# Group-wise routing with early full tiles in the second FFN, row scatters in pairs inside the recurrence, spaced row scatters behind it

### What does this kernel compute?

```python
def ffn(x):                       # 8 experts, F = 512; each token goes to one
    probs = softmax(x @ Wr)
    e = argmax(probs)
    return max(probs) * (gelu(x @ W1[e] + b1[e]) @ W2[e] + b2[e])

def attn(x):                      # D = 128, N = 32
    xa, z = split(x @ in_w.T + in_b)
    xc = silu(conv4(xa))
    for t in range(512):          # state s: 8 x 128 x 32
        s = clip(s * A + b_t * x_t, -10, 10)
        y_t = sum(c_t * s, -1)
    h = (y * silu(z)) @ out_w.T + out_b + x
    return layernorm(h) * ln_w + ln_b

x = x + 0.5 * ffn(layernorm(x))
x = x + attn(layernorm(x))
x = x + 0.5 * ffn(layernorm(x))
```

### What was edited?

The second FFN's routing is done group by group by a new class `Ranker`. Each expert has a region of DRAM rows; a token's row there is the number of tokens of that expert in earlier groups, plus its rank in its own group. A row holds the normalized token, the token, its gate and its number (258 floats), and T.x and T.xn become parts of one tile of rows. Groups 0 and 1 are ranked by VectorE between the steps of the recurrence, and GpSimd scatters their rows, two tiles at a time. `finish_attention`, `route` and `experts` behind the recurrence become one block, `tail`: tiles that the first two groups fill (9), then those that the third fills (8), then the rest, padded (22), are computed in this order, and between them the last group is normalized and ranked. SyncE loads a tile's 128 rows with a plain DMA; for the first 17 tiles it also loads the up weights and biases by DMA, for the others VectorE copies them; the down weights are read from the table in place. GpSimd scatters the results. The rows of groups 2 and 3 are scattered in threes, with a clearing of a 128 x 1024 scrap of SBUF between them.

```diff
+GATE_AT, TOKEN_AT, ROW = 2 * D, 2 * D + 1, 2 * D + 2
+SETS = ((0, 9), (9, 17), (17, USED))
+RANK_OPS, TABLE_OPS = 15, 16
+class Ranker:
...
+    def rank(self, dve, g, op, scores, inner, totals, counts_ready, scores_ready):
+        dve.wait_ge(chain, first + op) if first + op else None
+        if op == 0:
+            dve.wait_ge(*scores_ready)
+            made = dve.tensor_reduce(best, scores, AX.X, ALU.max)
...
+        elif op == 5:
+            dve.wait_ge(*counts_ready)
+            made = dve.tensor_tensor_scan(self.upto[:].rearrange("p e j -> p (e j)"), self.carry[:].rearrange("p e j -> p (e j)"), totals, 0.0, ALU.mult, ALU.add)
...
+        else:
+            made = dve.tensor_scalar(T.row[:, TIME_GROUPS[g], GATE_AT], self.total[:], 0.5, None, ALU.mult)
+    def scatter(self, pool, g, landed, tiles):
+        for n in tiles:
+            j = TIME_GROUPS[g].start + n * (L // P)
+            pool.indirect_dma_start(self.T.region, bass.IndirectOffsetOnAxis(ap=self.to[:, g, n:n + 1], axis=0), self.T.row[:, j, :],
+                                    None).then_inc(landed, 16)
+    def table(self, dve, n, op):
...
 def scan(nc, T):
...
+                    if k % 4 == 2 and k >= 10:
+                        scatter(k, 0)
+                    if k % 4 == 3 and k >= 11:
+                        scatter(k, 4)
...
+                    for g in range(2):
+                        for lo, hi, start in ((0, 5, (4 * g + 8) * CH + 12), (5, RANK_OPS, (4 * g + 9) * CH + 7)):
+                            if lo <= t - start + lo < hi:
+                                T.ranker.rank(dve, g, t - start + lo, T.logits[:], T.ranker.counted[:, 0:E * GT], T.ranker.counted[:, E * GT:],
+                                              (side_taken, side_no["counts", g] + 1), (side_taken, side_no["logits", g] + 1))
+                    start = 14 * CH + 8
+                    if 0 <= t - start < TABLE_OPS:
+                        T.ranker.table(dve, 0, t - start)
...
+def tail(nc, T, to):
+        OUTS, AHEAD, XT = 14, 8, 4
+        EARLY = SETS[2][0]
...
+            def _(pe):
...
+                def stages(first, end):
+                    for i in range(first, end):
+                        if i + 2 < USED:
+                            turn_in(i + 2)
+                        go_up(i)
+                        if i >= 1:
+                            go_down(i - 1)
...
+            def _(dve):
+                def take_weights(i):
+                    e = dve.value_load(T.tile_expert[0:1, i:i + 1], min_val=0, max_val=E - 1)
+                    dve.wait_ge(out_made, i - AHEAD + 1)
+                    dve.tensor_copy(weights[i % AHEAD][:], table[:, bass.ds(e * WROW, W2_AT)]).then_inc(w_made, 1)
...
+                rank(2, 0, 5)
+                take_x(0)
+                add(0)
+                take_x(1)
+                add(1)
+                H.root(dve)
+                steps(0, 1)
+                dve.wait_ge(H.chain, H.ROOT_OPS)
+                H.normalize_dve(dve, range(4, GT))
+                rank(2, 5, RANK_OPS)
+                steps(1, 2)
+                expand(0)
+                steps(2, 3)
+                expand(1)
+                steps(3, 4)
+                N.root(dve)
+                dve.wait_ge(N.chain, N.ROOT_OPS)
+                N.normalize_dve(dve, range(4))
+                steps(4, 5)
+                table_of(1)
+                steps(5, 7)
+                rank(3, 0, 5)
+                steps(7, 8)
+                rank(3, 5, RANK_OPS)
+                steps(8, 9)
+                table_of(2)
+                steps(9, EARLY - 2)
+                dve.wait_ge(K.chain, TABLED[2] - 2)
+                steps(EARLY - 2, USED)
+                give_out(USED - 2)
+                give_out(USED - 1)
...
+            def _(pool):
+                def scatter_apart(g):
+                    pool.wait_ge(K.chain, RANKED[g])
+                    for n, tiles in enumerate((range(3), range(3, 6), range(6, GT))):
+                        if n:
+                            pool.memset(idle[:, 2 * (g - 2) + n - 1, :], 0.0).then_inc(idled, 1)
+                        K.scatter(pool, g, T.scattered[g - 1], tiles)
+
+                scatter_apart(2)
+                give(0, 5)
+                pool.wait_ge(N.dve_normed, 4)
+                pool.wait_ge(N.act_normed, 4)
+                scatter_apart(3)
+                give(5, USED)
...
+            def _(sp):
+                def load(first, end):
+                    for i in range(first, end):
+                        if i >= AHEAD:
+                            sp.wait_ge(out_made, i - AHEAD + 1)
+                        if i >= OUTS:
+                            sp.wait_ge(stored[i % OUTS], 16 * (i // OUTS))
+                        at = sp.value_load(K.tile_row[0:1, i:i + 1], min_val=0, max_val=(RANKS * E + SPARE - 1) * P)
+                        sp.dma_start(rows[i % OUTS][:], T.region[bass.ds(at, P), :]).then_inc(loaded[i % AHEAD], 16)
+                        if i < EARLY:
+                            e = sp.value_load(T.tile_expert[0:1, i:i + 1], min_val=0, max_val=E - 1)
+                            sp.dma_start(weights[i % AHEAD][:], table[:, bass.ds(e * WROW, W2_AT)]).then_inc(loaded[i % AHEAD], 16)
+
+                sp.wait_ge(K.chain, TABLED[0])
+                sp.wait_ge(T.scattered[0], 16 * 2 * GT)
+                load(*SETS[0])
+                sp.wait_ge(K.chain, TABLED[1])
+                sp.wait_ge(T.scattered[1], 16 * GT)
+                load(*SETS[1])
+                sp.wait_ge(K.chain, TABLED[2] - 2)
+                for e in range(E):
+                    at = sp.value_load(K.pad_row[0:1, e:e + 1], min_val=e * RANKS * P, max_val=e * RANKS * P + TOK)
+                    sp.dma_start(T.region[bass.ds(at, P), :], T.pad[:]).then_inc(T.padded, 16)
+                sp.wait_ge(T.padded, 16 * (SPARE + E))
+                sp.wait_ge(T.scattered[2], 16 * GT)
+                load(*SETS[2])
```

More of the change, by code:

```diff
@@ L99, in build @@
         T.xa = sb("xa", [P, BATCH, L + 4])
-        T.give_to = sb("give_to", [P, TILES], U32)
-        T.tokens = [dram(f"tokens{n}", [TOK, TROW[n]]) for n in range(2)]
+        T.tokens = dram("tokens", [TOK, D])
+        T.region = dram("region", [(RANKS * E + SPARE) * P, ROW])
         T.ffn_out = dram("ffn_out", [USED * P, D])
@@ L238, in store_tokens @@
             sp.wait_ge(self.act_normed, (g + 1) * len(self.ACT_SHARE))
-            sp.dma_start(rows[:, group, :], T.xn[:, group, :]).then_inc(T.tokens_out[ffn], 16)
+            sp.dma_start(rows[:, group, :], T.xn[:, group, :]).then_inc(T.tokens_out, 16)
 def first_normalization(nc, T, a):
@@ L554, in _ @@
                 then(dve.tensor_scalar(T.tile_expert[:], tile_e[:], float(E - 1), None, ALU.min))
-                if not scatter:
-                    then(dve.tensor_copy(T.slot_of[:], best[:]))
+                then(dve.tensor_copy(T.slot_of[:], best[:]))
                 dve.wait_ge(low_used, NT)
@@ L560, in _, with experts @@
                 then(dve.tensor_copy(T.take_from[:], took[:]))
[L561 to L571, removed]
+def experts(nc, T):
+    tokens, tokens_out, to = T.tokens, T.tokens_out, T.ffn_out
     STAGES = TILES // RING
@@ L575, in sb @@
         def sb(name, shape, dt=F32):
-            return ctx.enter_context(nc.sbuf_tensor(tag + name, shape, dt))
+            return ctx.enter_context(nc.sbuf_tensor("e_" + name, shape, dt))
         loaded, stored = T.rows_loaded, T.outs_stored
-        in_place = lambda r: 16 * len(range(r, USED, RING))
-        before = lambda r: ffn * in_place(r)
         turned, x_made, w_made, up_made, h_made, down_made, out_made, sum_made = T.expert_sems
-        rows = [sb(f"rows{r}", [P, TROW[ffn]]) for r in range(RING)]
-        sums = [sb(f"sums{r}", [P, D]) for r in range(2)]
+        rows = [sb(f"rows{r}", [P, D]) for r in range(RING)]
         outs = [sb(f"outs{r}", [P, D]) for r in range(RING)]
@@ L673, in give_out @@
                         dve.wait_ge(stored[r], s * 16)
[L674 to L683, removed]
+                    dve.tensor_tensor(outs[r][:], down[r % 2][:, 0:D], weights[r % AHEAD][:, B2_AT:B2_AT + D],
+                                      ALU.add).then_inc(out_made, 1)
                 def stage(s, first, second, last):
@@ L707, in gather @@
                                             bass.IndirectOffsetOnAxis(ap=T.take_from[:, i:i + 1], axis=0)).then_inc(loaded[i % RING], 16)
[L709 to L724, removed]
+                pool.wait_ge(tokens_out, 16 * GROUPS)
+                for i in range(USED):
+                    gather(i, turned)
             @block.sync
@@ L729, in _ @@
                     sp.sem_clear(used)
[L730 to L736, removed]
+                for n in range(USED):
+                    sp.wait_ge(out_made, n + 1)
+                    sp.dma_start(to[n * P:(n + 1) * P, :], outs[n % RING][:]).then_inc(stored[n % RING], 16)
 def by_channel(T):
@@ L760, in __init__, with gather @@
```

(171 more changed lines are left out.)

373 lines of the change are left out of this document (285 added, 88 removed).

### Where does the old version spend its time?

How to read it: one execution, slowest core, us unless ns; L and a number is a source line. 1 busy time by engine, 2 the same in 40 slices (tenths; PEclk the granted TensorE clock), 3 DMA queues, 4 the chain that set the end, 5 groups by cost and what they waited for, 6 DMA issues and landing times. The chain is left out here.

```text
span 765.5 us, 17192 instructions
## 1 busy us (share of the span) xinstructions
PE 679.7 (89%) x5813; PEld 514.8 (67%) x5813; DVE 620.5 (81%) x2787; ACT 278.2 (36%) x973; POOL 308.8 (40%) x340
## 2 busy tenths in 40 slices
PE   8757999479999999999999999999999875977774
PEld 7747999456566667666666666676655665976663
DVE  6585676239999999999999999999999567765562
ACT  3313566244221114634334533324241231444342
POOL 0037760473342263234542441122140004787775
PEclk9677999789899999999999999999995776799997
DMA  9702331110000000000320000300000321322221
GB/s 278 203 14 60 80 77 41 44 28 2 1 1 3 5 25 2 2 2 2 63 23 1 2 1 3 56 2 1 1 2 1 56 55 13 80 60 67 67 71 29
DMA packets 40423, 29.16 MB, mean 38 GB/s; under 512 B 9037, under 2 KB 36401, under 8 KB 40336
## 3 DMA queue, kind: packets, MB, share of 16 engines
q1 hardware_dynamic: 34464, 16.13, 9.4%
q0 software_dynamic: 5392, 11.90, 6.2%
q10 hardware_dynamic: 480, 0.04, 0.0%
HBM read 17.08 MB, written 11.42 MB: 37 GB/s over the span
## 5 line engine op out<-in xcount | busy, mean ns | idle before, releaser
L1344 DVE CUSTOM_DVE_ANT_0 sc_state<-sc_scaled,bank 128x128 f32<-128x128 f32 x1024 | 246.5, 282 | 16.6 <-PE bank L1008 15.5
L1336 DVE TENSOR_TENSOR sc_scaled<-sc_state,bank 128x128 f32<-128x128 f32 x1024 | 243.9, 279 | 0.0
L1008 PE MATMUL bank<-sc_xd,sc_wb 32*128 32x256 f32 x1024 | 187.0, 418 | 5.6 <-DVE sc_state L1344 5.2
L1008 PEld LDWEIGHTS bank<-sc_xd,sc_wb 32*128 32x128 f32 x1024 | 111.8, 190 | 71.9 <-issue 44.3
L649 ACT ACTIVATE e_hidden<-bank,e_weights 128x128 f32<-128x128 f32 x312 | 89.3, 369 | 97.8 <-PE bank L615 97.8
L706 POOL DMA_INDIRECT e_rows<-tokens,take_from x78 | 85.1, 1091 | 36.2 <-issue 17.7
L664 DVE COPY e_weights<-tables 128x1156 f32 x78 | 63.0, 808 | 35.3 <-issue 35.2
L615 PE MATMUL bank<-e_xt,e_weights 128*128 128x128 f32 x624 | 86.1, 283 | 0.0
L1023 PE MATMUL bank<-sc_state,sc_cm 128*32 128x128 f32 x2048 | 85.3, 286 | 0.0
L624 PE MATMUL bank<-e_weights,e_hidden 128*128 128x128 f32 x624 | 84.3, 279 | 0.7 <-ACT e_hidden L649 0.7
L1006 PE MATMUL bank<-in_t,ident 128*128 128x256 f32 x256 | 82.3, 404 | 0.6
(11 more groups left out here) (243 smaller groups left out, 798.5 us busy)
## 6 DMA issues: line engine op xcount, KB each, us to landing
tokens<-xn SPq DMA_DIRECT2D x8, 512.0 KB, 7.1
ffn_out<-e_outs SPq DMA_DIRECT2D x39, 64.0 KB, 1.5
x<-L_attn_x SPq DMA_DIRECT2D x4, 512.0 KB, 6.4
tables<-L_ffn_W SPq DMA_DIRECT2D x1, 2048.0 KB, 8.9
tables<-L_ffn_W SPq DMA_DIRECT2D x8, 256.0 KB, 7.4
tokens<-x SPq DMA_DIRECT2D x4, 512.0 KB
e_rows<-tokens,take_from POOLq DMA_INDIRECT x78, 2.8
out<-e_outs,give_to POOLq DMA_INDIRECT x39, 2.6
```

What stands on the lines that cost most here:

```text
L1008: last = pe.matmul(u_bank[pair % 4][:, h * 256:(h + 1) * 256], wb[rows, m, h, a, :], xd[rows, m, :, :].rearrange("p i d -> p (i d)"), star ...
L1336: dve.tensor_tensor(scaled[:, h, :], state[:, old, h, :], decay[:, h, :], ALU.mult).then_inc(steps, 1)
L1344: dve._custom_dve(ADD_CLIP, out=state[:, new, h, :], in0=scaled[:, h, :], in1=u_bank[pair % 4][:, at:at + D], s0=10.0, s1=-10.0).then_inc( ...
```

### How long did it take before?

| | |
|---|---|
| median of 3 runs | 771.61 us (767.1 to 772.24) |
| profiled execution | 767.35 us, span 765.5 us |
| VectorE busy, 270 to 400 us (recurrence) | 129.72 of 130 us |
| 611.00 to 765.50 us: PE, VectorE, GpSimd busy | 110.66, 92.85, 94.60 of 154.5 us |
| granted PE clock, 634 to 658 and 658 to 763 us | 0.64 and 0.97 |
| bytes moved, first slice of 19 us and 658 to 763 us | 278 and 63 GB/s |

### What did the forecast say?

GpSimd was taken to bound the expert stage before; after, VectorE the first nine tiles and TensorE the other 30. Behind the recurrence 125 us against 162, plus 8 us in it: net -29 to -39, likeliest 734 us, range 716 to 752.

### What happened to the run time?

The edit saved 3.8% of the run time.

The kernel takes 739.47 us (median of 10 runs, 735.19 to 743.76) against 767.47 us before (ten runs; the three of the table ahead gave 771.61): the ratio is 0.9621, with a 95% interval of 0.9589 to 0.9653, so 28 us less. The profiled execution has a span of 741.3 us against 765.5 us. The busy time by stretch shows where these 24.2 us come from. First the kernel before: the recurrence, the 50 us behind it without tiles, the expert stage. (Columns: stretch, length, then busy us and instructions of PE, PE's weight load, VectorE, ScalarE and GpSimd, then granted clock, DMA share, GB/s.)

The account below looks back on a forecast made before the run.

Parts of the forecast that it names:

- The 2.85 us a tile forecast for GpSimd: Expert stage before the change: a gather (1079 ns) and a scatter (1177 ns), each with 0.30 us of issue, set the pace.
- TensorE's step: Second FFN: TensorE needs 2.14 us a tile for turning, up and down, and sets the pace of the later tiles.
- Start-up: Behind the recurrence in the changed kernel, before tiles are computed: about 8 us.
- The first nine tiles: Right behind the recurrence: VectorE carries 0.95 us a tile, 25 us of small operations and 12 of wide ones, about 45 us.
- The other 30: Tiles after the first nine: they go at TensorE's 2.14 us each, 64 us in all.
- The end: Last scatter and drain of the second FFN: about 8 us.
- The sum of the forecast: Behind the recurrence 125 us against 162 before, with 8 us more inside the recurrence.
- The 39 us at the other end: Larger end of the forecast net gain, -29 to -39 us, depending on whether the last group's scatters hold tile 17 up.
- the 734 us called likeliest: Whole kernel: likeliest time 734 us, with a range of 716 to 752.
- The hold-up of tile 17: Second FFN: the last group's scatters may hold tile 17 up or not; net gain 29 to 39 us accordingly.
- 46 small operations: Added to a VectorE that is full in the recurrence: 46 x 0.17 = 8 us.
- The strongest rival, early loads at 63 GB/s: Early tiles' loads: 7.3 us a tile, 125 us for 17, kernel about 800 us; held unlikely, slower by over 1%: 0.03.

### Why was the prediction right, and where its terms were not?

The main cause of the 28 us is the tile's pace: with GpSimd's gather of rows replaced by a plain load from SyncE in the kernel before, the sorting so left out and nothing else changed, the time fell from 765.7 to 739.1 us, 26.6 us. The early start is second: the change with every tile held back until the last group was routed took 753.9 us, 14.4 us more than the 739.5 us of the change. Two losses take about as much as the second gives: a longer recurrence and the pad stores, which fill the unused slots of the last tiles.

- That GpSimd, with a gather and a scatter a tile, sets the pace of the expert stage before was right, and so was TensorE's pace after, for the last 24 tiles (busy 47.95 of 47.98 us). Before, GpSimd was busy 85.07 of the stage's 114.5 us, and its idle time was its own issue but for 3.0 us; after, it waits for VectorE. The 2.85 us a tile forecast for GpSimd fits the stage (112.6 us for 39 tiles, 2.9 each) as a mean of two things: where the chain runs on GpSimd alone, gather and scatter with two issue gaps take 2.6 us (0.98 + 1.02 + 2 x 0.30), and seven times the chain waits 2.8 to 3.9 us for a gather and its rows. The run with plain loads took both away, so it does not tell the two apart.
- TensorE's step was mis-sized: 2.14 us a tile was one tile's chain of turn, up and down, while in a full pipeline at full clock turning adds 0.11 us and not 0.33, and the trace repeats every 1.90 us.
- The Trainium skill, "DMA: Bandwidth & Descriptors", section "SWDGE vs HWDGE vs iDMA", says that descriptors of a DMA from GpSimd are computed in software on it, those of SyncE by hardware. The trace fits: 1079 ns of GpSimd for a gather, and 0.35 us of SyncE for a load of a tile's rows, 1.1 us with the read of its row number.
- Behind the recurrence's last gated columns (at 617.8 us in the change) 125 us were forecast and 123.5 measured, but that nearness is luck: the parts differ and cancel. Start-up took 9.3 us, not 8. The first nine tiles took 34.4 us, not 45. The other 30 took 71.5 us, not 64: six at 2.7 us, a wait of 7.3 us, and 24 at 2.0 us. The end took 8.3 us, as forecast.
- For the first nine tiles VectorE was to set the pace, full for 45 us. It was not full: it was busy 26.1 of the 34.4 us, as part of its routing falls ahead of tile 0 and behind tile 9. TensorE was busy 27.3 us at a granted clock of 0.78, and 4.9 of its 7.1 idle us were waits for VectorE. From 627 to 635 us it ran at 0.50, the lower of its two levels (1.2 GHz), after waits of 1.9 and 2.2 us for weights. So no one engine set the pace of these tiles, and the forecast had no term for the clock.
- The sum of the forecast, 125 against 162 us and 8 us more in the recurrence, gives 29 us less, or 738.4 us from the 767.35 of the profiled run. The 39 us at the other end, and with it the 734 us called likeliest, come from no term of that sum: holding tile 17 up can only take from the gain.
- The hold-up of tile 17 was named, with the wrong cause: the last group's row scatters. They are issued by 672.7 us; the wait ends at 685.0 us behind eight pad stores that SyncE issues one by one in 8.7 us, with the last one's landing (1.86 us) and the load (2.07 us) behind them. With the pads stored at the start of the recurrence the kernel took 731.3 us, 8.2 us less, and TensorE no longer waited for rows; behind the recurrence that was 5.6 us. Without the clearings between the scatters it took 737.1 us, the same ratio as the change (0.9625 and 0.9621), so no cost of the scatters' spacing shows.
- The Trainium skill, "Trainium Kernel Development and Optimization", section "Key Constraints", says that the DMAs of all issuing engines run on the same 16 DMA engines and interleave, and that issuing from several engines at once saves only their issue time. In this gap the issue time was the larger part, 8.7 us on SyncE, with the DMA engines busy 0.45 of it; spreading the stores over several engines was not tried.
- The recurrence was to grow by 8 us for 46 small operations. VectorE's busy time in it grew by 8.1 us (425.47 to 433.53), as forecast, but its length by 12.8 us in the profiled run (442.1 to 454.9). The rest is VectorE's idle time, most of it for TensorE's input products (19.3 us against 15.5), and it goes with the granted clock. With the pads stored early the same steps took 450.0 us at a mean clock of 0.96, with no early tiles 451.8 us at 0.95, and in the change 454.9 us at 0.94. In the change TensorE ran at 0.50 for the last 31 us of the recurrence, after being busy 29.2 of 30 us at 1.00 ahead of it, and VectorE was busy only 26.3 of these 31 us. So about 8 us are the change's, and the other 5 the clock's in that run; the forecast had no term for them.
- The strongest rival, early loads at 63 GB/s, did not come: the stretch of the first nine tiles moved 177 GB/s and the six behind 215, and TensorE waited 5.5 us in all for weights.
- An early start is not worth the work that it moves: the early tiles run beside VectorE's work for the last group, and in part at the lower clock, at 3.4 us each against 1.9 us, so 15 of them return some 14 us and not the 28 that they cost in a full pipeline. The forecast had allowed for that, and for more, with 5 us each for the first nine, which took 3.8.

### What carries over to other kernels?

Price an early start by how fast the early work can run beside what it overlaps, not by the idle time that it fills. When two indirect DMAs a tile are on one engine, moving one of them away may be worth as much as the whole redesign, and one edit that leaves the sorting out shows it (26.6 us of 28 here). When two profiles of the same steps differ, compare their granted clocks before a cause is sought in the edit: here 450.0 and 454.9 us of recurrence went with 0.96 and 0.94. A chain of small DMAs that are ready long before the data they guard should be issued ahead of the queue's waits: here eight stores on SyncE cost 6 to 9 us because they stood behind loads that were themselves held back.

### What was not expected of the hardware?

Some VectorE operations that run beside one of GpSimd's clearings of 128 x 1024 floats are held until it is over, others are not. In the change a cast of eight elements per partition starts at 664.71 us and takes 1.00 us; the clearing starts at 664.71 too and takes 0.96 us. VectorE's and GpSimd's rows (start us, us):

```profile
664.71 1.00 DVE L302 CAST rk_pad_row<-rk_base 128x8 int32<-128x8 f32 x1
```

```profile
664.71 0.96 POOL L1850 MEMSET ta_idle<- 128x1024 f32 x1
```

In the run without early tiles, where no clearing runs at that moment, the same cast takes 0.17 us:

```profile
649.76 0.17 DVE L302 CAST rk_pad_row<-rk_base 128x8 int32<-128x8 f32 x1
```

With the pads stored early, where a clearing starts at 663.66 us and the cast at 663.67, it takes 1.00 us again, and with the clearings left out 0.17. Of four normalizations beside the clearing at 642.56 us one takes 0.98 us, where those beside no clearing take 0.34. The statistics of the tokens beside the clearing at 637.80 us keep their 0.28 us. In the recurrence, where VectorE is full, one of the two writes of gates starts at 430.27 us, beside a product of GpSimd's that began at 430.13, and takes 0.95 us; the same operation takes 0.18 behind the recurrence.

The Trainium skill, "SBUF — State Buffer", section "SBUF: two separate sides", says that a pair of SBUF ports is shared by the two engines, and that a GpSimd operation and a VectorE operation in a mode that uses two ports exclude each other: whichever starts first holds the pair for its whole instruction. The cast and the normalization agree with it; which mode they ran in, no row shows. The clearings' holds cost nothing that the times show, as the run without clearings tells.
